# An attention layer and six local-attention layers on one core: a TensorE tile of 768 instructions, a final norm in groups, another opening

### What is the reference?

```python
x = L0_attn_x                                   # (1, 2048, 128) f32
x = x + layernorm(attn(layernorm(x)))           # 16 heads of 8, causal softmax over 2048 keys
x = x + layernorm(local(layernorm(x)))
def local(x):                                   # 6 layers
    for i in range(6):
        # shift half of the channels by a token; 16 heads of 64, q and k l2-normed, rotary,
        # windows of 32 queries against 64 keys, softmax, output projection
        x = attn_layer(shift_tokens(x), Wqkv[i], q_scale[i], k_scale[i], Wo[i]) + x
        # layernorm, (x @ W1 + b1) split in a and gate, a * gelu(gate), @ W2 + b2 (width 341)
        x = ffn_layer(shift_tokens(x), ln_g[i], ln_b[i], W1[i], b1[i], W2[i], b2[i]) + x
    return x
```

### Which lines change?

The local layers' matrix products on TensorE are cut into more instructions, in most tiles 17 products more, each of two passes and each pass with its weight load; 226 waits that are always met are put ahead of the last `xT` step. The final norm is made in three groups (8, 6 and 2 tiles of the sequence), the first two of them inside iterations 96 and 97, and is stored in three transfers. In the opening ScalarE makes the second and third bf16 part, GpSimd loads the key stacks and the first unit's maxima are moved by ScalarE's queue.

```diff
+CLOSING = {NTILE: (0, 8), NTILE + 1: (8, 14)}
+LAST = (14, 16)
...
+        def idle(pe, n):
+
+            for _ in range(2 * n):
+                pe.wait_ge(identb_ready, 1)
...
@@ sync
-                        sp.wait_ge(parts_ready, 6 * b + 3 * s + i + 1)
+                        sp.wait_ge((parts_ready, part_1, part_2)[i], 2 * b + s + 1)
...
-                if what == "turn":
-                    maxima(k, k % 2, i[0])
+                if what == "turn" and (k, i[0]) != (0, 0):
+                    maxima(sp, k, k % 2, i[0])
...
-            sp.wait_ge(all_done, 1)
-            sp.dma_start(out.rearrange("b (t p) c -> p (b t) c", p=P), x[:, :, :]).then_inc(out_done, 16)
-            sp.wait_ge(out_done, 16)
+            for lo, hi in (*CLOSING.values(), LAST):
+                sp.wait_ge(all_done, hi)
+                sp.dma_start(out.rearrange("b (t p) c -> p (b t) c", p=P)[:, lo:hi], x[:, lo:hi, :]).then_inc(out_done, 16)
+            sp.wait_ge(out_done, 16 * (len(CLOSING) + 1))
@@ gpsimd
             gp.dma_start(ident[:, :], a["c_ident"]).then_inc(ident_in, 16)
+            gp.memset(arena[64:P, 0:4096], 0.0).then_inc(stack_clear, 1)
+            gp.memset(arena[64:P, 8192:12288], 0.0).then_inc(stack_clear, 1)
...
-            gp.memset(arena[64:P, 0:4096], 0.0).then_inc(stack_clear, 1)
-            gp.memset(arena[64:P, 8192:12288], 0.0).then_inc(stack_clear, 1)
-            for b in range(4):
-                gp.wait_ge(parts_out[b], 96)
+            gp.wait_ge(stack_clear, 2)
+            for c, (lo, hi) in enumerate(CHUNKS):
+                for b in range(lo, hi):
+                    gp.wait_ge(parts_out[b], 96)
+                stack(gp, 0, 0, (1,), QC * lo, QC * hi, first_keys[c])
             gp.wait_ge(v_ready, 4)
+            gp.wait_ge(mpart_ready, 1)
...
             for g in range(1, NHG):
+                if g == 1:
+                    gp.wait_ge(max_in, 32)
@@ scalar
+            def rest(j):
+
+                for i, less, j, done in ((1, less_1, j, part_1), (2, less_2, j - 1, part_2)):
+                    if 0 <= j < 2 * NQC:
+                        raw, p3 = ((raw_q, parts_q), (raw_k, parts_k))[j % 2]
+                        cols = slice(QC * (j // 2), QC * (j // 2) + QC)
+                        act.wait_ge(less, j + 1)
+                        act.activation(p3[i][:, cols], raw[:, cols], ACT.Copy).then_inc(done, 1)
...
-                stack(act, 0, 0, (1,), QC * lo, QC * hi, first_in[c])
...
+            maxima(act, 0, 0, 0)
...
+                if n in CLOSING:
+                    token_major(n - NTILE, *CLOSING[n])
...
+                if n in CLOSING:
+                    final_scale(n - NTILE, *CLOSING[n])
@@ tensor
+                    if c == NQC - 1:
+                        idle(pe, 113)
                     pe.wait_ge(x_norm, 4 * c + 4)
...
+                def columns(s, b):
+
+                    if t == 6:
+                        return (128, 128, 128, 128)
+                    if (s, b) == (1, 1) and not turned_back(t):
+                        return (256, 128, 128)
+                    return (256, 256)
+
                 def project(s, b):
 
-                    return mm(bank[:, 2 * s + b, :], resid[:, own], wqk[:, 1024 * s + 512 * b:1024 * s + 512 * b + 512],
-                              start=True, stop=True)
+                    lo = 0
+                    for m in columns(s, b):
+                        o = 1024 * s + 512 * b + lo
+                        last = mm(bank[:, 2 * s + b, lo:lo + m], resid[:, own], wqk[:, o:o + m], start=True, stop=True)
+                        lo += m
+                    return last
...
-                    for odd in range(2):
-                        last = mm(bank[DH * odd:DH * odd + DH, 7, :], keys, wv2[:, :, odd, :], start=True, stop=True)
+                    for i in range(4):
+                        for odd in range(2):
+                            last = mm(bank[DH * odd:DH * odd + DH, 7, P * i:P * i + P], keys, wv2[:, 2 * i:2 * i + 2, odd, :],
+                                      start=True, stop=True)
...
+                if n in CLOSING:
+                    finish(*CLOSING[n])
@@ vector
+            def second(j):
+
+                b, s = j // 2, j % 2
+                raw, p3 = ((raw_q, parts_q), (raw_k, parts_k))[s]
+                cols = slice(QC * b, QC * b + QC)
+                ve.wait_ge(part_1, j + 1)
+                ve.tensor_tensor(raw[:, cols], raw[:, cols], p3[1][:, cols], ALU.subtract).then_inc(less_2, 1)
...
-                    for i in range(3):
-                        ve.tensor_copy(p3[i][:, cols], raw[:, cols]).then_inc(parts_ready, 1)
...
+                    ve.tensor_copy(p3[0][:, cols], raw[:, cols]).then_inc(parts_ready, 1)
+                    ve.wait_ge(parts_ready, j + 1)
+                    ve.tensor_tensor(raw[:, cols], raw[:, cols], p3[0][:, cols], ALU.subtract).then_inc(less_1, 1)
+                    if j:
+                        second(j - 1)
...
+            def final_rows(i, lo, hi):
+
+                ve.wait_ge(scale_ready, 2 * NQC + i + 1)
+                for t in range(lo, hi):
+                    ve.scalar_tensor_tensor(out=x[:, t, :], in0=z[:, t, :], scalar=stat[:, 2, t:t + 1], in1=kept[:, t, :],
+                                            op0=ALU.mult, op1=ALU.add).then_inc(all_done, 1)
...
-            norm(1, x[:, :, :], z, zsq)
-            step(ve.tensor_tensor(z, z, over(4, C), ALU.mult))
-            ve.tensor_tensor(x[:, :, :], kept[:, :, :], z, ALU.add).then_inc(all_done, 1)
+            final_sums(len(CLOSING), *LAST)
+            final_rows(len(CLOSING), *LAST)
```

More of the change, by code:

```diff
@@ L382, in build @@
         parts_ready = sem("parts_ready")
+        first_keys = [sem(f"first_keys_{c}") for c in range(len(CHUNKS))]
+        part_1 = sem("part_1")
+        part_2 = sem("part_2")
+        less_1 = sem("less_1")
+        less_2 = sem("less_2")
         pattern_ready = sem("pattern_ready")
@@ L551, in ones_row, with maxima @@
             eng.dma_start(kst[ROWS:ROWS + 3, slot], a["c_ones"].rearrange("r (h t) -> r h t", h=HG)).then_inc(done, 16)
+        def maxima(eng, g, slot, u):
+            eng.wait_ge(mpart_ready, NQC * g + u + 1)
+            unit = max_parts[bass.ds(NQC * g + u, 1)]
+            eng.dma_start(unit.rearrange("g i m q -> m (g i) q"), mpart).then_inc(max_out, 16)
+            eng.wait_ge(max_out, 16 * (NQC * g + u + 1))
+            wait(eng, max_in, 16 * (NQC * g + u))
+            eng.dma_start(qst[ROWS:ROWS + 3, bass.ds(slot, 1), :, QC * u:QC * u + QC],
+                         unit.rearrange("g i (h t) q -> i g h (t q)", h=HG)).then_inc(max_in, 16)
         @block.sync
@@ L744, in _ @@
                                    bias=b_qk[:, s:s + 1]).then_inc(qk_read, 1)
[L745 to L748, removed]
-                stack(act, 0, 0, (1,), QC * lo, QC * hi, first_in[c])
+                    rest(2 * b + s - 1)
+            rest(7)
+            rest(8)
+            for b in range(4):
+                act.wait_ge(parts_out[b], 96)
             def exps(k):
@@ L764, in exps, with token_major, final_scale @@
                             scale((s - CLOSE - 2) // 2)
+            def token_major(i, lo, hi):
+                act.wait_ge(last_ready, i + 1)
+                for h in range(2):
+                    act.activation(x[:, lo:hi, 64 * h:64 * h + 64], bank[:, h, 0:64 * (hi - lo)].rearrange("p (t c) -> p t c", c=64),
+                                   ACT.Copy).then_inc(last_read, 1)
+            def final_scale(i, lo, hi):
+                j = 2 * NQC + i
+                act.wait_ge(mean_square, j + 1)
+                act.activation(stat[:, 5, lo:hi], stat[:, 4, lo:hi], ACT.Ln).then_inc(mean_log, 1)
+                act.wait_ge(mean_log, j + 1)
+                act.activation(stat[:, 2, lo:hi], stat[:, 5, lo:hi], ACT.Exp, scale=-0.5).then_inc(scale_ready, 1)
             def scale(i):
@@ L880, in _ @@
             flat(act, it)
[L881 to L886, removed]
+            token_major(len(CLOSING), *LAST)
+            final_scale(len(CLOSING), *LAST)
         @block.tensor
@@ L922, in scores_for_max @@
                         if first == u:
-                            pe.wait_ge(first_in[n], 16 * (18 + 2 * (n == 0)))
+                            pe.wait_ge(first_in[n], 16 * (9 + 2 * (n == 0)))
+                            pe.wait_ge(first_keys[n], 16 * 9)
                 wait(pe, piece_read, NPC * g + i - 1)
@@ L1027, in it, with finish @@
                 own = slice(P * t, P * t + P)
-                def project(s, b):
-                    return mm(bank[:, 2 * s + b, :], resid[:, own], wqk[:, 1024 * s + 512 * b:1024 * s + 512 * b + 512],
-                              start=True, stop=True)
+                def columns(s, b):
[4 more added lines that the diff above has]
+                    return (256, 256)
+                def project(s, b):
+                    lo = 0
[4 more added lines that the diff above has]
```

(54 more changed lines are left out.)

### What does the profiler show before the change?

One profiled execution on the slowest core, in us unless ns is written; L12 is line 12 of the kernel. 1 busy time (PEld: TensorE's weight loads), 2 busy tenths in 40 slices (PEclk: granted clock), 3 DMA queues, 4 the chain that ended last, 5 costly groups with the idle time before them and its releaser, 6 DMA issues.

```text
span 2407.0 us, 84984 instructions
## 1 busy us (share of the span) xinstructions
PE 2188.4 (91%) x36372; PEld 1409.1 (59%) x36372; DVE 1953.8 (81%) x2629; ACT 1703.0 (71%) x3482; POOL 1235.7 (51%) x658
## 2 busy tenths in 40 slices
PE   3689999997599999999999999999999999999994
PEld 2233333332266776776676767776766777667663
DVE  7688777775588888888888888888888888888884
ACT  1245666666377877877777878878778788788783
POOL 2500101000566766666666666766666667667660
PEclk8799999999799999999999999999999999999996
DMA  4500303001011112111121112111121111211110
GB/s 123 61 1 3 42 2 42 2 2 45 14 33 29 34 42 64 35 31 33 49 57 33 32 31 60 51 29 34 33 64 42 33 32 43 63 34 33 29 34 23
DMA packets 69750, 88.80 MB, mean 37 GB/s; under 512 B 23102, under 2 KB 38524, under 8 KB 69356
## 3 DMA queue, kind: packets, MB, share of 16 engines
q1 hardware_dynamic: 63238, 73.44, 11.9%
q0 software_dynamic: 5056, 8.73, 2.8%
q10 hardware_dynamic: 1080, 1.18, 0.4%
HBM read 28.56 MB, written 4.39 MB: 14 GB/s over the span
## 4 chain that ended last, share of the span: by engine, by line
PE 54%; DVE 18%; issue 14%; POOL 8%; ACT 5%; DMA 1%; DVEq 0%; ACTq 0%; POOLq 0%; SPq 0%
PE bank L1037 9%; PE bank L1031 7%; PE bank L1052 5%; PE bank L971 5%; PE bank L931 5%; PE bank L1059 4%; PE bank L953 4%; PE bank L1046 4%; POOL arena L702 4%; PE bank L1142 3%; PE bank L1088 3%; DVE arena L1260 2%; POOL arena L723 2%; POOL arena L712 2%; DVE arena L1381 2%
## 5 line engine op out<-in xcount | busy, mean ns | idle before, releaser
L702 POOL TENSOR_TENSOR arena<-arena 128x1024 f32<-128x1024 f32 x192 | 539.3, 2809 | 167.5 <-ACT arena L788 165.5
L760 ACT ACTIVATE arena<-bank 128x512 f32<-128x512 f32 (+3 forms) x640 | 317.6, 550 | 219.2 <-PE bank L953 126.2
L1037 PEld LDWEIGHTS bank<-ident,arena 128*128 128x128 f32 x3072 | 339.7, 141 | 195.4 <-issue 106.3
L1037 PE MATMUL bank<-ident,arena 128*128 128x128 f32 x3072 | 424.1, 278 | 23.1 <-DVE arena L1394 10.7
L813 ACT ACTIVATE arena<-bank 128x512 f32<-128x512 f32 x768 | 416.7, 600 | 33.0 <-PE bank L1037 29.3
L1260 DVE TENSOR_REDUCE arena<-bank 128x1 f32<-128x1024 f32 (+7 forms) x384 | 335.4, 909 | 93.8 <-PE bank L934 52.4
L788 ACT ACTIVATE arena<-bank 128x1024 f32<-128x1024 f32 x192 | 195.4, 1018 | 282.5 <-PE bank L1031 281.8
L723 POOL TENSOR_TENSOR arena<-arena 128x1024 f32<-128x1024 f32 x96 | 182.7, 1903 | 402.0 <-ACT arena L788 402.0
L1031 PE MATMUL bank<-wqk,arena 128*128 128x512 f32 x768 | 373.7, 610 | 2.1 <-DVE arena L1352 2.1
L1381 DVE TENSOR_REDUCE arena<-arena 128x16 f32<-128x1024 f32 x192 | 233.6, 1217 | 156.1 <-POOL arena L708 144.2
L1374 DVE TENSOR_TENSOR arena<-bank,arena 128x1024 f32<-128x1024 f32 x192 | 234.2, 1220 | 8.0 <-ACT arena L788 5.1
(11 more groups left out here) (153 smaller groups left out, 3496.1 us busy)
## 6 DMA issues: line engine op xcount, KB each, us to landing
arena<-arena SPq DMA_DIRECT2D x768, 64.0 KB, 2.0
arena<-qk_parts POOLq DMA_DIRECT2D x54, 128.0 KB, 9.3
wqk<-in_L_ffn_Wqkv SPq DMA_DIRECT2D x12, 512.0 KB, 3.7
qk_parts<-arena SPq DMA_DIRECT2D x24, 128.0 KB, 2.9
wv<-in_L_ffn_Wqkv SPq DMA_DIRECT2D x6, 512.0 KB, 4.3
wo<-in_L_ffn_Wo SPq DMA_DIRECT2D x6, 512.0 KB, 3.5
w<-in_L_ffn_W SPq DMA_DIRECT2D x6, 341.0 KB, 3.3
out<-x SPq DMA_DIRECT2D x1, 1024.0 KB, 5.1
```

Source lines behind the costliest of these rows:

```text
L702: gp.tensor_tensor(rots[:, s], raw_qk[:, s], tab(l, t, s, 1).to_broadcast([P, H, DH]), ALU.mult).then_inc(done, 1)
L760: act.activation(ring[:, u % 8, lo:QC], bank[:, 4 + u % 3, lo:QC], ACT.Exp, scale=SCALE1).then_inc(exp_done, 1)
L1037: last = pe.transpose(bank[:, out + b, P * (i % 4):P * (i % 4) + P], src[:, i].rearrange("p h d -> p (h d)"), ident[:, :])
```

### How long did it take before?

| | |
|---|---|
| median of 3 runs | 2413.99 us (2407.53 to 2414.46) |
| the profiled execution | 2408.78 us, span 2407.0 us |
| TensorE busy (PE) | 2188.4 us, 91% |
| VectorE, ScalarE, GpSimd busy | 1953.8, 1703.0, 1235.7 us |
| last stage, 770 to 1090 us: PE, DVE, ACT, POOL | 310.2, 274.2, 254.7, 217.1 us of 320 |
| granted clock of TensorE there; in the first 110 us | 1.00; 0.86 and 0.69 |
| instructions | 84984 |

### What happened to the run time?

Change in run time: -3.6%.

The changed kernel takes 2323.52 us (median of 4 runs, 2322.64 to 2328.0) against 2412.1 us before (median of 4 with one more run): ratio 0.9639, 95% interval 0.9618 to 0.9659. 88.6 us went, 36 us more than the 53 forecast from 2414.

The account below looks back on a forecast made before the run. The prediction took TensorE, stopped by its instruction stream, to bound the last stage from near 622 us. From 2414 us it took 34 (stops), 9 (end) and 10 (opening): 2361 us, 8 times in 10 between 2335 and 2392.

Parts of the forecast that it names:

- tiles of equal length would hold the places still: Local layers, TensorE: one length for every tile keeps instruction stops in place; a third or more of tiles show harmless places.
- of 45 us of stops, 34 come back: Local layers: of 45 us of TensorE stops in the small value and score products, 34 us are saved.
- a quarter turn into waits for VectorE: Local layers: what is not saved of TensorE's 45 us of stops becomes waits for VectorE.
- The added products cost nothing: Local layers, TensorE: cutting products is nearly free, 0.87 ns a column in small instructions against 0.84 in large ones.
- The end: 9 us forecast: Final norm and store: doing only two tiles' norm at the end saves net 9 us, after a 5 us charge.
- the 6 us forecast: Final stretch from the norm's first sum to the end: 20.4 us becomes an estimated 6 us over two tiles.
- the charge of 5 us for 14 tiles' norm inside the drain: Drain before the end: VectorE's added norm work, an estimated 10 us where slack is short, charged at 5 us.
- The opening: 10 us forecast: Kernel start: earlier maxima and shared casts, less a charge for constants and key stack issue, save net 10 us.
- ScalarE's queue for the first maxima: Opening: the first maxima take 10.4 us to be stored behind other transfers; ScalarE's queue should save 7 us.
- Sharing the casts between VectorE and ScalarE: Opening: sharing the casts saves about 4 us.
- The 3 us charged for later constants and GpSimd's slower issue: Opening: later constants and GpSimd's slower issue of the key stack cost some 3 us.
- later group-1 stack: Opening: the second maxima take 6.1 us to be stored; the later stack of group 1 should save 2 us.

### Why was the prediction right in its direction and too small?

**The main cause: TensorE's instruction stream no longer stops.** The prediction said that TensorE stands still because its instructions do not arrive, in drifting places, and that tiles of equal length would hold the places still. The first half is shown. The stops stand at block edges, that is, at every 256th instruction, where the instructions of the next fetch begin, and 64 of the 67 stood where an edge lay 159 or more instructions deep in one of the two dense sections of a tile (the 128 small value products and the 128 small score products, 256 instructions each). The second half holds on average: a tile of the kernel before has 698 to 704 instructions, which puts the edges at another depth each time; in the changed kernel most tiles have 766 and some up to 782, but a layer's 16 tiles make 48 blocks and two instructions, so the edges stay within 43 places, but for one tile. In the changed kernel one stop of 0.7 us is left of 67 stops and 62.8 us, and the time from the first to the last tile's score products fell from 1706.1 to 1654.2 us, at a granted clock of 1.00 in both. With the coarse products put back alone the kernel took 2380.6 us, and 74 stops of 65.4 us were back; that is 51.6 us more than the changed kernel with only its first maxima moved to another queue (2329.0 us on the same chip). Length alone is not enough: with the finer products kept and the tiles moved 55 or 32 places against the blocks, by fewer or more idle wait instructions, it took 2366.6 and 2380.6 us. The 226 idle waits of the change choose the place; they do no other work.

The Trainium skill, in "Runtime: NRT & Kernel Launch", section "Instruction fetch mechanics", states that the stream is refilled in blocks of 256 instructions (16 KiB). By that, the trace agrees: 288 packets of 16.4 KB for 73792 instructions. The same section holds that the cost of crossing a block is mostly hidden, since instructions are issued more slowly than they arrive. Here the measurement decides against it: in the dense products a load and its product are issued each 12 ns, and an edge deep in such a section cost 0.3 to 2.3 us. In 282 such stops of four kernels TensorE went on 1.19 to 1.60 us after the record of the last fetch ended.

**The step that failed: of 45 us of stops, 34 come back.** This term of the sum was mis-sized most; it measured 52.0 us. Two things were wrong. The list of waits showed 45.1 us of stops, where the gaps between weight loads show 62.8; a short product's record hides the first 0.2 us of every stop. And I let a quarter turn into waits for VectorE; these fell from 6.4 to 3.5 us in the local layers. Of the stops removed, 84% came back as time.

**The added products cost nothing**, as the step said: from score products to score products, the 28 tiles of the kernel before without a stop took 17.29 us (median), and the 95 of the changed kernel 17.29. The 67 steps with a stop took 18.00. So the finer products gained nothing by themselves either.

**The end: 9 us forecast, 16.7 measured.** The final stretch from the first sum of the norm went from 20.4 to 5.5 us, the 6 us forecast. Left out were the 32 small transposes and four copies ahead of it, 3.25 us before and 0.86 after. And the charge of 5 us for 14 tiles' norm inside the drain was too large: from the last tile's score products to the end of its work it was 30.2 us before and 30.8 after. The group of 8 tiles did hold TensorE up. It put 2.18 us of VectorE's work ahead of the maxima of the last scores, and TensorE's waits for VectorE's last addition of a tile's feed-forward (L1450 before, L1542 now) rose from 3.4 to 5.7 us. In the rest of the drain the mean granted clock was 0.74 instead of 0.64, and that rest took 25.2 us instead of 26.7; that the clock alone gave this back is a reading, and no run separates it.

**The opening: 10 us forecast, 16.9 measured, and by other terms.**
- ScalarE's queue for the first maxima, forecast to save 7 us, saved nothing: store and reload took 12.9 us before and 14.9 after, and with SyncE's queue put back alone the ratio to the kernel before was the same 0.9639, and store and reload took 14.1. This step failed. The first score of the exponent pass is ready at 70.3 us instead of 81.7 because all that stands ahead of the store is earlier, 55.4 for 68.75 us. The reloads before, which the 12.9 us and the second maxima below include:

```profile
79.20 2.45 DMA arena<-max_parts
...
107.66 2.26 DMA arena<-max_parts
```

- Sharing the casts between VectorE and ScalarE: 21.4 us to 13.6, 7.8 saved for 4 forecast.
- The 3 us charged for later constants and GpSimd's slower issue: no wait for a constant stands in the chain, and what the issue of the key stack cost is not separated. GpSimd issued the last of it from 54.6 to 59.5 us, beside the store, and store and reload are 1.2 to 2.0 us longer than before. Moving GpSimd's fills saved instead. In the kernel before two tiny VectorE steps took 3.13 and 3.53 us, each until a GpSimd fill ended. Both take 0.17 us after.
- The rest is the second maxima: 8.3 us of store and reload stood in the chain before, none after. From the first score of the exponent pass to the local layers it was 542.9 us before and 537.4 after, so 5.5 us of the 8.3 show. Which of later group-1 stack and earlier start did that was not tried.

The range ended at 2335 and the time was 2323.5: the three terms that save were each too small, so their errors added.

### What carries over to other kernels?

Where an engine issues hundreds of tiny instructions in a microsecond, look for stops without a releaser inside them, number the instructions, and see whether they fall at one place modulo the block. Then make the repeated body, or a round of several bodies, a whole number of blocks and choose the place by moving it; lengthen it by cutting large products, which was free here, and not by waits, which cost about 0.1 us for each instruction. Size such stops by the starts of the shortest records, not by the idle time between modelled ends.

### What did the runs show of the hardware?

- The 226 waits that are always met stand in the trace of the changed kernel as 112 instructions, most with two waits, 106 ns apart (median), from 591.5 to 603.8 us. They cost nothing here only because VectorE's norm took as long: with 55 instructions fewer, TensorE stood until 605.9 us for that norm. With 32 more, the first projection of the local layers began at 611.1 us, against 609.8 and 608.6 us in the two kernels of the same chip with the 226 waits.
- A VectorE step of 16 elements a partition waits for a GpSimd fill. GpSimd's timeline and VectorE's, kernel before:

```profile
9.12 3.51 POOL L665 MEMSET arena<- 64x4096 f32 x1
12.57 3.54 POOL L666 MEMSET arena<- 64x4096 f32 x1
...
62.70 3.50 POOL L671 MEMSET arena<- 64x4096 f32 x1
```

```profile
9.53 3.13 DVE L1212 TENSOR_SCALAR stat<-stat 128x16 f32<-128x16 f32 x1
12.70 2.29 DVE L1213 TENSOR_TENSOR arena<-x,stat 128x2048 f32<-128x2048 f32 x1
...
62.70 3.53 DVE L1271 TENSOR_SCALAR arena<-arena 128x16 f32<-128x16 f32 x1
```

The small step ends at 12.66 us, with the first fill (12.63), and the later one at 66.23, with its fill (66.20). The large step behind it took 2.29 us under the second fill and as much without one in the changed kernel, so it is the kind of step and not its size that waits. The Trainium skill, in "SBUF — State Buffer", section "Who interferes with whom", describes a port pair that VectorE and GpSimd share under an exclusive lock. By that, the trace agrees for this small step: 3.13 us beside a fill, 0.17 us without.
